# Graph layer with gated cells on one core: cell output summed on DVE before TensorE turns it, last group turned tile by tile, new order of slots

## What was changed

The cell's result was n + z(h - n) in the form of two addends, n and z(h - n), and TensorE added the four addends of a group's two cells while it turned them: 16 products for each group. Now ScalarE makes a third sigmoid, 1 - z = sigmoid(-a), DVE makes z h (`keep`) and (1 - z) n (`renew`) and adds the four parts up (`add_up`), and TensorE makes four transposes of the sum. In the last group DVE adds only three of the parts; TensorE turns this partial sum early, adds the last part with one product for each tile, in four PSUM banks, and `block_out` and the stores follow tile by tile. DVE's `n_argument` and `cell_out` are split so that other work stands between their parts. Tile 11 joins the tiles whose sums TensorE makes, and the lists of TensorE, ScalarE and DVE have new orders.

```diff
@@ -48,7 +48,7 @@
-ON_PE = (2, 5, 8)
+ON_PE = (2, 5, 8, 11)
 DIAGS = 4
@@ -84,6 +84,7 @@
         gb = sb("gb", [P, 2, 2])
+        ngb = sb("ngb", [P, 2, 1])
         stat = sb("stat", [P, NT, 6])
@@ -170,7 +171,9 @@
-        gates = [(part(12288 + 1024 * c, BLK), part(12800 + 1024 * c, BLK)) for c in range(2)]
+        resets = [part(12288 + 1024 * c, BLK) for c in range(2)]
+        news = [part(15360 + BLK * c, BLK) for c in range(2)]
+        keeps = [[part(12800 + 1024 * c, BLK) for c in range(2)], [part(17408 + BLK * c, BLK) for c in range(2)]]
         states = [[(part(18432 + 2048 * p + 1024 * c, BLK), part(18944 + 2048 * p + 1024 * c, BLK)) for c in range(2)]
@@ -294,7 +299,7 @@
-        OWN, SUPPORT, SIGMOIDS, N_STEPS = 3, 3, 2, 2
+        OWN, SUPPORT, SIGMOIDS, N_STEPS, PARTIAL = 3, 3, 3, 2, 2
         def wait_mask(engine, u):
@@ -323,8 +328,9 @@
-        def out_bank(g):
-            return 2 if g == NB - 1 else 6
+        def out_part(g, k):
+            return ps[:, 2 + k, 0:P] if g == NB - 1 else ps[:, 6, k * P:(k + 1) * P]
@@ -558,8 +564,8 @@
             for g in range(NB):
-                pool.wait_ge(o_done, g + 1)
                 for k in range(KT):
+                    pool.wait_ge(o_done, KT * g + k + 1)
                     pool.indirect_dma_start(out, index(KT * g + k, RID), osb[:, g % 2, k, :], None)\
@@ -854,7 +860,7 @@
                 if g:
-                    pe.wait_ge(o_done, g)
+                    pe.wait_ge(o_done, KT * g)
                 for h in range(H):
@@ -862,62 +868,104 @@
             def turn_out(g):
-                pe.wait_ge(cell_done, 2 * g + 2)
-                pe.wait_ge(esb_done, g + 1)
-                if out_bank(g) != 6:
-                    pe.wait_ge(sig_done, SIGMOIDS * 2 * g + 1)
-                addends = [part_ for cell in states[g % 2] for part_ in cell]
+                if g < NB - 1:
+                    pe.wait_ge(o_sum, g + 1)
+                    pe.wait_ge(esb_done, g + 1)
+                    for k in range(KT):
+                        last = transpose(out_part(g, k), states[g % 2][0][0][:, k * P:(k + 1) * P], ident[:, :])
+                    last.then_inc(o_t, 1)
+                else:
+                    pe.wait_ge(cell_done, 2 * NB)
+                    for k in range(KT):
+                        mm(out_part(g, k), states[g % 2][1][1][:, k * P:(k + 1) * P], ident[:, :],
+                           start=False, stop=True).then_inc(o_t, 1)
+            def turn_early(g):
+                pe.wait_ge(vg, PARTIAL * NB)
+                pe.wait_ge(sig_done, SIGMOIDS * 2 * g + SIGMOIDS)
+                pe.wait_ge(n_in, N_STEPS * 2 * g + N_STEPS)
                 for k in range(KT):
-                    for i, part_ in enumerate(addends):
-                        last = mm(ps[:, out_bank(g), k * P:(k + 1) * P], part_[:, k * P:(k + 1) * P], ident[:, :],
-                                  start=(i == 0), stop=(i == len(addends) - 1))
-                last.then_inc(o_t, 1)
+                    mm(out_part(g, k), states[g % 2][0][0][:, k * P:(k + 1) * P], ident[:, :], start=True, stop=False)
...
             head_product(NB * H - 1)
-            own(0, 0)
+            own(0, 0, R, Z)
+            slots(2, 0, 2)
             turn(1)
-            slots(2)
+            slots(2, 2, 6)
             turn(3)
-            support(0, 0)
+            own(0, 0, N_)
+            support(0, 0, R)
             edge(0)
-            own(0, 1)
+            support(0, 0, Z)
+            own(0, 1, R)
+            support(0, 0, N_)
+            own(0, 1, Z)
+            slots(5, 0, 1)
             support(0, 1, R)
-            slots(5, 0, 1)
+            slots(5, 1, 2)
             support(0, 1, Z)
-            slots(5, 1, 2)
+            own(0, 1, N_)
+            slots(5, 2, 3)
+            support(0, 1, N_)
+            slots(5, 3, 4)
             turn(4)
-            support(0, 1, N_)
-            slots(5, 2)
+            slots(5, 4, 5)
             turn(6)
             own(1, 0)
-            slots(8)
+            slots(8, 0, 2)
             turn(7)
+            slots(8, 2, 3)
+            support(1, 0, R)
+            slots(8, 3, 4)
+            support(1, 0, Z)
+            own(1, 1, R)
+            turn(9)
             turn_out(0)
-            support(1, 0)
+            support(1, 0, N_)
+            own(1, 1, Z)
             edge(1)
-            own(1, 1)
-            turn(9)
-            support(1, 1)
+            slots(11, 0, 1)
+            own(1, 1, N_)
+            slots(11, 1, 2)
             turn(10)
-            own(2, 0)
-            turn(11)
+            support(1, 1, R)
+            slots(11, 2, 3)
+            support(1, 1, Z)
+            own(2, 0, R)
+            turn(12)
+            support(1, 1, N_)
+            own(2, 0, Z)
+            support(2, 0, R)
+            own(2, 0, N_)
+            support(2, 0, Z)
+            own(2, 1, R)
             turn_out(1)
-            support(2, 0)
-            own(2, 1)
+            support(2, 0, N_)
+            own(2, 1, Z)
+            turn(13)
             edge(2)
-            turn(12)
-            turn(13)
-            support(2, 1)
             turn(14)
+            own(2, 1, N_)
+            support(2, 1, R)
             turn(15)
-            own(3, 0)
-            support(3, 0)
+            support(2, 1, Z)
+            own(3, 0, R)
+            support(2, 1, N_)
+            own(3, 0, Z)
+            support(3, 0, R)
+            own(3, 0, N_)
+            support(3, 0, Z)
+            own(3, 1, R)
             turn_out(2)
-            own(3, 1)
+            support(3, 0, N_)
+            own(3, 1, Z)
             edge(3)
+            own(3, 1, N_)
             support(3, 1)
+            turn_early(3)
             turn_out(3)
@@ -1132,14 +1180,20 @@
-            def sigmoids(g, c):
+            R, Z, W = 0, 1, 2
+            def sigmoid(g, c, k):
                 n = 2 * g + c
-                for k in range(SIGMOIDS):
-                    act.wait_ge(sup_part, SUPPORT * n + k + 1)
-                    if n >= 2:
-                        act.wait_ge(cell_done, n - 1)
-                    activation(gates[c][k], ps[:, gate_banks(g, c)[k], :], ACT.Sigmoid, bias=gb[:, c, k:k + 1])\
-                        .then_inc(sig_done, 1)
+                act.wait_ge(sup_part, SUPPORT * n + min(k, Z) + 1)
+                if k == Z and g >= 2:
+                    act.wait_ge(o_t, g - 1)
+                if k != Z and g:
+                    act.wait_ge(cell_done, n - 1)
+                to = (resets[c], keeps[g % 2][c], news[c])[k]
+                by = ngb[:, c, :] if k == W else gb[:, c, k:k + 1]
+                activation(to, ps[:, gate_banks(g, c)[min(k, Z)], :], ACT.Sigmoid, bias=by,
+                           scale=-1.0 if k == W else 1.0).then_inc(sig_done, 1)
             def tanh(g, c):
@@ -1156,50 +1210,70 @@
             slot_exponentials(0)
+            slot_exponentials(1)
             dense_copy()
-            slot_exponentials(1)
+            diagonals(2)
             support_copy(1)
-            diagonals(2)
             support_copy(2)
             support_copy(3)
+            sigmoid(0, 0, R)
             slot_exponentials(2)
-            sigmoids(0, 0)
+            diagonals(5, 0, 1)
+            sigmoid(0, 0, Z)
+            sigmoid(0, 0, W)
+            diagonals(5, 1, 2)
+            edge_copy(0)
+            diagonals(5, 2, 4)
+            sigmoid(0, 1, R)
+            diagonals(5, 4, 5)
             tanh(0, 0)
-            edge_copy(0)
-            diagonals(5, 0, 3)
-            sigmoids(0, 1)
-            diagonals(5, 3)
+            sigmoid(0, 1, Z)
+            sigmoid(0, 1, W)
             support_copy(4)
-            tanh(0, 1)
             slot_exponentials(3)
             support_copy(5)
+            tanh(0, 1)
             support_copy(6)
...
             support_copy(7)
+            sigmoid(1, 0, R)
             support_copy(8)
+            sigmoid(1, 0, Z)
+            sigmoid(1, 0, W)
+            support_copy(9)
             slot_exponentials(4)
-            sigmoids(1, 0)
+            diagonals(11, 0, 2)
+            edge_copy(1)
+            diagonals(11, 2, 3)
             tanh(1, 0)
-            edge_copy(1)
-            sigmoids(1, 1)
-            support_copy(9)
+            sigmoid(1, 1, R)
             support_copy(10)
+            support_copy(11)
+            sigmoid(1, 1, Z)
+            sigmoid(1, 1, W)
+            slot_exponentials(5)
             tanh(1, 1)
...
@@ -1445,6 +1519,7 @@
                 tr(v.tensor_tensor(gb[:, c, :], bi[:, 2 * c, 0:2], bi[:, 2 * c + 1, 0:2], ALU.add))
+            tr(v.tensor_scalar(ngb[:, :, :], gb[:, :, 1:2], -1.0, None, ALU.mult))
             dve.wait_ge(hu_split, 2)
@@ -1573,42 +1648,64 @@
-            def n_argument(g, c):
+            def reset(g, c):
                 n = 2 * g + c
-                r, _ = gates[c]
-                u, _ = states[g % 2][c]
                 if g >= 2:
...
```

(165 more changed lines are left out.)

## What the kernel has to compute

```python
def gru_cell(x, hstate, Wih, Whh, bih, bhh):
    ir, iz, inn = split(x @ Wih.T + bih, 3); hr, hz, hn = split(hstate @ Whh.T + bhh, 3)
    r = sigmoid(ir + hr); z = sigmoid(iz + hz); n = tanh(inn + r * hn)
    return (1.0 - z) * n + z * hstate

# layer 1: h is 2048 x 128 (float32), adj 2048 x 2048, about 0.2% of it nonzero beside the diagonal
dn = de = diag(adj); a = adj without its diagonal
edge_output = gru_cell(a @ h, h, edge_Wih, edge_Whh, edge_bih, edge_bhh)
edge_support = mean over 3 heads of gat_head(h, a, a, W, v)   # softmax attention over the neighbours
node_output = gru_cell(edge_support, h, node_Wih, node_Whh, node_bih, node_bhh)
x = x + de[:, None] * edge_output + dn[:, None] * node_output
```

## Where the time went without the edit

| | |
|---|---|
| time, median of 3 runs | 343.47 us (341.36 to 343.48) |
| profiled execution | 344.25 us, its span 342.5 us |
| busy: PE / DVE | 255.2 us (75%) / 253.3 us (74%) |
| busy: ACT / POOL | 214.7 us (63%) / 215.3 us (63%) |
| mean granted TensorE clock | 0.896 of full speed |
| DMA | 48.86 MB, mean 143 GB/s |

### Its profile

How to read it: one execution, slowest core, us unless ns; L and a number is a source line. 1 busy time by engine, 2 the same in 40 slices (tenths; PEclk the granted TensorE clock), 3 DMA queues, 4 the chain that set the end, 5 groups by cost and what they waited for, 6 DMA issues and landing times.

```text
span 342.5 us, 4098 instructions
## 1 busy us (share of the span) xinstructions
PE 255.2 (75%) x1358; PEld 163.6 (48%) x1358; DVE 253.3 (74%) x559; ACT 214.7 (63%) x285; POOL 215.3 (63%) x177
## 2 busy tenths in 40 slices
PE   0469659596758759597779788989996999999610
PEld 0466436253434435264358678753441746464410
DVE  3879889979999999855478574994699898942310
ACT  1399998989998989979912279028577243440200
POOL 1169797788987987577788277777777730504040
PEclk9989987898998888789885799998999999999865
DMA  7999778786658933000442382222222200000000
GB/s 198 416 359 361 269 258 330 209 310 245 226 156 325 384 134 122 2 9 10 106 190 80 142 293 56 55 50 55 55 56 55 50 31 3 23 8 23 10 33 4
DMA packets 26745, 48.86 MB, mean 143 GB/s; under 512 B 8992, under 2 KB 13472, under 8 KB 24416
## 3 DMA queue, kind: packets, MB, share of 16 engines
q1 hardware_dynamic: 22176, 39.80, 33.0%
q0 software_dynamic: 3856, 8.42, 9.0%
q10 hardware_dynamic: 688, 0.33, 0.3%
HBM read 44.15 MB, written 4.39 MB: 142 GB/s over the span
## 4 chain that ended last, share of the span: by engine, by line
DVE 28%; PE 18%; POOL 14%; issue 13%; ACT 12%; SPq 8%; DMA 4%; POOLq 0%; DVEq 0%
POOL col L558 8%; DVE lst L1313 6%; DVE lst L1316 5%; DVE arena L1305 4%; PE ps L594 4%; PE ps L872 3%; POOL arena L518 3%; ACT arena L1014 3%; ACT arena L1016 3%; ACT arena L1020 3%; SPq L395 3%; SPq L412 3%; DMA row<-in_adj 3%; DVE ps L1574 2%; PE ps L850 2%
## 5 line engine op out<-in xcount | busy, mean ns | idle before, releaser
L518 POOL TENSOR_SCALAR arena<-arena 128x1024 uint8<-128x1024 f32 x25 | 90.7, 3629 | 14.1 <-ACT arena L1016 13.3
L594 PE MATMUL ps<-arena 128*128 128x512 f32 x128 | 74.1, 708 | 29.7 <-DVE arena L1305 19.3
L558 POOL DMA_INDIRECT col<-h2e,ls x60 | 57.2, 953 | 24.5 <-issue 18.0
L594 PEld LDWEIGHTS ps<-arena 128*128 128x128 f32 x128 | 25.3, 219 | 53.7 <-DVE arena L1305 23.2
L1305 DVE SCALAR_TENSOR_TENSOR arena<-ps,arena 128x1024 f32<-128x1024 f32 x32 | 38.7, 1209 | 16.2 <-ACT arena L1022 16.2
L583 PE MATMUL ps<-ident,col 128*128 128x128 f32 x256 | 36.5, 290 | 14.4 <-DMA col<-in_adj 12.2
L563 POOL DMA_INDIRECT out_x<-arena,ls x16 | 16.6, 1038 | 44.6 <-DVE arena L1608 40.6
L583 PEld LDWEIGHTS ps<-ident,col 128*128 128x128 f32 x256 | 32.4, 152 | 22.8 <-issue 22.6
L1014 ACT ACTIVATE arena<-ps,tinyb 128x1024 f32<-128x1024 f32 x32 | 35.3, 1104 | 8.4 <-PE ps L583 8.4
L1313 DVE MAX8 lst<-row 128x8 f32<-128x2048 f32 x16 | 36.5, 2283 | 3.2 <-POOL row L483 3.2
L1020 ACT ACTIVATE arena<-arena,negone 128x1024 f32<-128x1024 f32 x32 | 36.7, 1148 | 1.0
(11 more groups left out here) (178 smaller groups left out, 416.8 us busy)
## 6 DMA issues: line engine op xcount, KB each, us to landing
col<-in_adj SPq DMA_DIRECT2D x16, 1024.0 KB, 7.1
row<-in_adj SPq DMA_DIRECT2D x16, 1024.0 KB, 4.9
arena<-xh_sorted SPq DMA_DIRECT2D x1, 2048.0 KB, 8.7
h2e<-hz SPq DMA_DIRECT2D x1, 1056.0 KB, 3.9
arena<-in_x SPq DMA_DIRECT2D x4, 256.0 KB, 4.9
col<-h2e,ls POOLq DMA_INDIRECT x60, 2.6
lists<-lst,posu POOLq DMA_INDIRECT x16, 2.2
xh_sorted<-arena,posu POOLq DMA_INDIRECT x16, 2.8
```

Of the source, the lines that this page charges most:

```text
L518: pool.tensor_scalar(mask_bytes[:, PAIR * m:PAIR * m + PAIR, b * BLK:(b + 1) * BLK], rec[:, u % RECS, :, :], 32.0 / LEAST, ONE, ALU.is_lt, ...
L558: pool.indirect_dma_start(near[:, FIRST[t] + r, :], None, h2e_d, index(t, IDX + r))\
L594: mm(ps[:, 6, :], msg[:, j, :], wgt[:, u % RING, i, :], start=(j == 0), stop=(j == NT - 1))\
```

## Expected

DVE and PE were taken as close to full in turn, with gathers fixing when DVE can start its tiles. 343.5 - 3.0 (PE's run to its last support) - 5.0 (tail) = 335.5 us, range 331.5 to 340 us.

## On the chip

| | before | after |
|---|---|---|
| time, median | 343.47 us | 331.19 us (330.07 to 333.01) |
| profiled execution / its span | 344.25 / 342.5 us | 333.01 / 331.2 us |
| busy: PE / DVE / ACT | 255.2 / 253.3 / 214.7 us | 245.0 / 255.8 / 223.0 us |

The account below looks back on a forecast made before the run.

Parts of the forecast that it names:

- The tail: After the last product: eight early passes, then two passes and one DVE operation release the first store; 5.0 us saved.
- The term ahead of the tail: PE's run to its last support: 6.6 us less to do, but a later start and lost slack; 3.0 us saved.
- the step that failed: DVE's last tile: six additions (4.1 us) come in, tile 11's 3.1 us leave; ends 1 us later, plus 0.5 for softmax.
- The count of tile 11 on DVE: DVE's list before its last tile: tile 11's twelve operations, 3.1 us, leave it when the tile moves to PE.
- start later and lose slack: PE's run to its last support: 6.6 us less work, of which only 3.0 us were counted as saved.
- The turning of group 2 behind DVE's last tile: PE, late in the run: four transposes (about 0.45 us) replace 32 passes of a group, giving back 3.3 us.
- Tile 11 on TensorE: PE before the late turnings: three slots at 1.13 us less four transposes add 2.9 us.
- squeeze two operations under one tanh: In the tail: DVE fits two operations under one tanh and early passes end late, taking 0.9 us off 5.9 us.
- close to full in turn: From 245 to 298 us DVE works 49.55 of 53 us, PE 49.48; from 298 to 320 PE 19.89 of 22.
- the turnings of groups 1 and 2: On PE, both late: four transposes of a ready sum replace 32 passes, giving back 3.3 us each.
- The strongest way to slower: Additions and resets waiting on PE and ACT open gaps on strictly ordered DVE; ends near 347 us; slower given 0.05.
- 0.17 us a pass: PE's old last turning, 5.47 us, in the tail; two passes after the change were priced at 0.34 us.

## Looking back

### Why the prediction was right in its direction and too small in its sum

- **The main cause.** The sum of the four parts of a group moved from TensorE (32 passes of 0.11 us, 3.6 us a group) to DVE (three additions of 0.60 to 0.71 us), and TensorE turns it in 0.44 us. With the 32 passes put back for three groups, and all else as in the new kernel, the kernel took 342.2 us, ratio 0.9933 to the kernel before: 10.0 of 12.3 us gone. The new order and tile 11's move are what lets it count: with the new arithmetic in the old order, and tile 11 on DVE, the kernel took 340.9 us, ratio 0.9904. The new order with tile 11 on TensorE and the sum left on TensorE took 340.7 us, ratio 0.9897. Either half alone, with the last group done in the new way in both, gives less than a third of the gain by the medians (a third to a half by the profiles); the effects do not add.
- **The sizes.** The tail begins at the end of the last n argument, the operation of DVE that the last tanh waits for. Forecast were 3.0 us ahead of the tail and 5.0 us in it. By the profiles it is 7.2 us ahead of the tail (4.16 until the last operation of DVE's last tile, 3.07 from there to the last n argument) and 5.6 us in it. The term ahead of the tail was mis-sized by more than a factor of two.
- **DVE's last tile: the step that failed.** The prediction had it end 1.5 us later: six additions, 4.1 us, less tile 11's 3.1, and 0.5 for a softmax that waits. Its last operation started 4.16 us sooner, counted from a common mark (the start of DVE's softmax for tiles 4 to 6, 242.2 and 243.8 us into the two profiles): 5.7 us off. Three things were missing. First, DVE's waits, 3.1 us together: for ScalarE in the middle of each softmax (four of 0.4 us), for the turning of group 0 (0.5 us) and two others (1.1 us). All are gone in the new kernel; in the old order with the new arithmetic only the four for ScalarE are left, so the order removed these and the arithmetic the rest. Second, about 0.6 us of work, half an n argument, now stands behind the last tile and not ahead of it. Third, operations that stood behind the one they need, 0.71 us apart, now follow others at 0.60; the remainder, about 1.8 us, is put down to this by subtraction, an estimate. With tile 11 on DVE in both, the last tile comes 3.34 us sooner in the new order than in the old, the 0.6 us included. The count of tile 11 on DVE was sound: put back there, it brought the last tile 3.13 us later. The prediction had no term for the waits that the new order would fill.
- **TensorE's run: started sooner and paused less.** The prediction let TensorE "start later and lose slack", and so kept 3.0 us of 6.6. In the new kernel's chain of waits TensorE takes over at 272.1 us, 28.4 us behind the mark, and works without a pause to the last support; in the kernel before it took over 43.0 us behind it. The turning of group 2 behind DVE's last tile was rightly priced: forecast 3.3 us, measured 3.58 less 0.44. In that stretch TensorE's busy time fell by 2.5 us and its idle time by 0.7 us, so that the match of 3.3 with 3.07 us for the whole stretch is in part luck.
- **A term read from a row that was not TensorE's pace.** Tile 11 on TensorE was put at 2.9 us, with three slots at 1.13 us. In that row (clock 1.00) TensorE followed ScalarE, which wrote the diagonals of one slot every 1.17 us. In the new kernel a slot of tile 11 took 0.86 us, and the move cost TensorE 2.1 us.
- **The tail: right in kind, a little small.** Forecast was that the first store comes 5.0 us sooner, because early passes, one last product a tile and stores by tile replace 32 passes and four output operations. It came 5.63 us sooner. DVE does squeeze two operations under one tanh, and the last multiplication starts at 314.94 us, 0.5 us after tanh's end; the last products could start 0.4 us after that multiplication, when the early passes left TensorE. The early turn and the stores by tile are 1.8 us of it by the profile: done like the other groups, the last one had its first store 5.36 us after the last n argument, for 3.53.
- **The bound: half right.** The prediction called two engines close to full in turn. They are coupled as well: DVE's output operations wait for TensorE's turning, TensorE's turning for DVE's sum. Adding 3.1 us to DVE cost 3.6 us by the profiles (2.5 by the ratios), adding 9.0 us to TensorE cost 9.4 us (10.0), while taking DVE's nine additions away, 5.5 us, gave 1.4 us (1.6). The turnings of groups 0 and 1 were thus not beside the path: 5.65 us of the 9.4 stood ahead of DVE's last tile. The prediction had counted the turnings of groups 1 and 2 only.
- **The strongest way to slower did not come about.** It was that additions on a strictly ordered DVE list open gaps there, with the last tile 10 us later. With the new arithmetic in the old order DVE's last tile starts 57.55 us after the mark, 2.3 us later than before the change, but by work and not by gaps: DVE is busy for 3.6 us more, and its waits fell from 3.1 to 1.5 us. The gap opens on TensorE, which waits 3.4 us for the sum of group 1. Even so the tail keeps that kernel ahead.
- **A rate taken from a row without its reason: the clock.** The kernel before turned its last group, behind a wait of 3.05 us in which TensorE did nothing, at a granted clock of 0.69 on average, with 0.50 (1.2 GHz) in its middle: 0.17 us a pass in place of 0.11. The forecast of the tail took 5.47 us and 0.17 us a pass as they stood, so the cost was in the sum. Fewer passes behind that wait are worth more than their full-speed length. The Trainium skill, TensorE: Matmul & The Clock Gate, Part 1, gives idle and busy states of 1.2 and 2.4 GHz. The traces agree: whole windows show a granted clock of 0.50 or of 1.00. Windows of the kernel before, the wait and the turning:

```profile
318.57:321.62 3.05, 0.00 (x1) 0.00 (x0) 2.07 (x3) 0.72 (x1) 0.00 (x0) 1.00 0.00 0
321.62:327.10 5.48, 5.47 (x32) 5.28 (x32) 0.00 (x0) 0.00 (x0) 0.00 (x0) 0.69 0.02 6
```

- **What stays open.** How large the order's part is: by the profiles, which count only the changed stretch of one execution each, it is 2.4 us; by the ratios, whose intervals are about 1% wide, 6.5 us. Likewise the early turn and the stores by tile: 1.7 us by the profile, 3.7 by the ratios. No kernel with the order of before and tile 11 on TensorE was run, and none that changes the order of one engine alone, so it is not shown which engine's list brought the gain.

### What to carry to other kernels

When two engines both work for about 90% of a stretch or more and wait for one another, price a change by pairs: what leaves one is worth its length only if the other's list is made to keep up, by relief or by filling its short waits. Before adding work to a strictly ordered engine, list its waits inside the stretch, the 0.4 us ones too, and see which an independent operation can fill; here the new order brought DVE's last tile about 2.7 us forward for the same work, where six additions had been counted at 4.1 us. Before a rate is read from a row, see whether that engine set it: the 1.13 us of a slot was ScalarE's pace, and TensorE alone took 0.86. Moving additions from identity products to the vector engine was a bargain here, where each product takes two passes: 28 passes, 3.1 us a group, for three operations of 0.6 us on an engine that had room for them.

### What the runs showed of the hardware that was not expected

- A TensorE transpose of 128x128 float32 is listed as one record, where a product with the identity is two, with a mean of 277 ns in the kernel after. Four in a row take 0.44 us on the chain: start to start they are 0.11 us apart, and a sum has to go by this spacing. The Trainium skill, TensorE: Matmul & The Clock Gate, Part 4, gives about 275 ns for a transpose of 128x128 bf16 in one kernel's context. The 277 ns measured here for float32 are close to it.
- Two DVE operations of 128x512 float32 follow each other at 0.60 us where neither needs the other, at 0.71 us where the second reads what the first wrote.
- The clock fell inside a stretch in which TensorE worked 46.71 of 51.70 us. In the kernel after, behind a wait of 2.5 us for the bank that ScalarE's third sigmoid reads, TensorE was granted the lower level (1.2 GHz), and a product of two passes took 2.07 us in place of 1.02. In the kernel before, it kept a clock of 1.00 behind a wait of 2.73 us for diagonals (262.06 us). The fall cost the new kernel nothing that shows: up to 255 us its chain of waits is GpSimd's gathers. The wait, the product, and the window over it:

```profile
PE ps L841 <- ACT arena L1195: 2.5, 1, 2.5
248.48 2.07 PE L841 MATMUL ps<-h2t,wt 128*128 128x512 f32 x2 [2.51 <-ACT arena L1195]
248.40:250.40 2.00, 1.92 (x3) 0.89 (x4) 2.00 (x9) 2.00 (x8) 1.39 (x3) 0.50 0.14 34
```
